# Edge softmax without the mask, with a separator row per head and index rows by transfer

### What does this kernel compute?

```python
qi, kj, vj = q[dst], k[src], v[src]
alpha = sum(qi * kj, axis=-1) / sqrt(64)
m = segment_max(alpha, dst)
ex = exp(alpha - m[dst])
denom = segment_sum(ex, dst)
out = segment_sum(ex / (denom[dst] + 1e-16) * vj, dst)
```

### Which lines change?

Each head gets 17 rows in place of 16. The 17th holds a very low score and a break, set once, which separates the heads, so the scan over row ends needs no separate column. The mask, its tables and its addition go. The ends of the forward scan and the mark sums are copied out of PSUM in one instruction, after which the four carried values are set by a strided copy. PE reads the carried rows directly from the scan's output, with a shift, and the copies of shifted rows go. The row numbers for the gathers are brought by SyncE transfers, where DVE copied them; SyncE's loads now wait for the scores of the chunk that used the buffer. The clearing of semaphores moves behind the step tables.

```diff
-R = H * T
+TD = T + 1
+R = H * TD
...
-        self.mask = sb("mask", [EP, 2 * NSTEP], BF16)
...
-            cnt.mark(dve.tensor_scalar(m2[:, 0, :], st.row[:, :], 0.0, NEG, ALU.is_lt, ALU.mult))
-            cnt.chain(dve.tensor_scalar(m2[:, 1, :], st.row[:, :], float(P - 1), NEG, ALU.is_gt, ALU.mult))
-            dve.tensor_tensor(st.mask[:, :], m2[:, 0, :], m2[:, 1, :], ALU.add)
...
-        score = sb("score", [EP, RING, H, T])
-        masked = sb("masked", [EP, H, T])
-        marks = sb("marks", [EP, 2, H, T])
+        score = sb("score", [EP, RING, H, TD])
+        marks = sb("marks", [EP, 2, H, TD])
         marksT = sb("marksT", [R, 2, EP])
         mark_sum = sb("mark_sum", [R, 2])
         fwd = sb("fwd", [R, EP])
         bwd = sb("bwd", [R, EP])
         carry_in = sb("carry_in", [R, 2])
         seg = sb("seg", [R, EP])
-        ex = sb("ex", [EP, RING, H, T])
-        row = sb("rows", [1, 5, H, T + 1])
-        before = sb("before", [1, H, T])
+        ex = sb("ex", [EP, RING, H, TD])
+        row = sb("rows", [1, 5, R + 2])
...
-                wait(sp, S["onehotT"], (k.c - RING + 1) * SPC)
+                wait(sp, S["scored"], (k.c - RING + 1) * SPC)
+                sp.dma_start(idx[:, k.ring, :], st.src[:, ds(k.c * T, T)]).then_inc(s_idx[k.ring], 16)
...
+            pool.memset(marks[:, :, :, T:TD], NEG).then_inc(S["marks_set"], 1)
...
-                        pool.wait_ge(S["idx_staged"], k.c + 1)
+                        pool.wait_ge(s_idx[k.ring], 16 * k.turn + 16)
...
+            dve.memset(score[:, :, :, T:TD], NEG)
...
-            def stage_idx(k):
-
-                dve.tensor_copy(idx[:, k.ring, :], st.src[:, ds(k.c * T, T)]).then_inc(S["idx_staged"], 1)
...
-                if s == 0:
-                    dve.wait_ge(S["scored"], (k.c + 1) * SPC)
-                    wait(dve, S["scoreT"], k.c)
-                    dve.tensor_tensor(masked[:, :, :], score[:, k.ring, :, :],
-                                      st.mask[:, ds(k.c * T, T)].unsqueeze(1).broadcast_to([EP, H, T]),
-                                      ALU.add).then_inc(S["masked"], 1)
...
-                        dve.tensor_copy(row[:, RF1, :, 0], row[:, RFO, :, T])
-                    dve.tensor_copy(row[:, RF1, :, 1:T + 1], rows3[:, 0, :, :])
-                    dve.tensor_copy(row[:, RB0, :, 0:T], rows3[:, 2, :, :])
-                    dve.tensor_copy(row[:, RF0, :, 1:T + 1], rows3[:, 1, :, :]).then_inc(S["fwd_rows"], 1)
+                    dve.tensor_copy(row[:, RF0:RB0 + 1, 1:R + 1], rows3).then_inc(S["fwd_rows"], 1)
                     dve.wait_ge(S["fwd_rows"], 3 * k.c + 1)
-                    dve.tensor_tensor_scan(flat(RFO), flat(RF0), flat(RF1), NEG, ALU.add, ALU.max
-                                           ).then_inc(S["fwd_rows"], 1)
+                    if k.within(1, NCH):
+                        dve.tensor_copy(row[:, RF1, 0:R:TD], row[:, RFO, T:R + 1:TD]).then_inc(S["fwd_rows"], 1)
+                    else:
+                        dve.memset(row[:, RF1, 0:R:TD], NEG).then_inc(S["fwd_rows"], 1)
                     dve.wait_ge(S["fwd_rows"], 3 * k.c + 2)
-                    dve.tensor_copy(before[:, :, :], row[:, RFO, :, 0:T]).then_inc(S["fwd_rows"], 1)
+                    dve.tensor_tensor_scan(row[:, RFO, 0:R + 1], row[:, RF0, 0:R + 1], row[:, RF1, 0:R + 1], NEG,
+                                           ALU.add, ALU.max).then_inc(S["fwd_rows"], 1)
...
-                    dve.tensor_copy(row[:, RB1, :, 0:T], rowb).then_inc(S["bwd_rows"], 1)
-                    dve.wait_ge(S["bwd_rows"], 3 * k.c + 1)
-                    dve.tensor_tensor_scan(flat(RBO)[:, ::-1], flat(RB0)[:, ::-1], flat(RB1)[:, ::-1], NEG,
-                                           ALU.add, ALU.max).then_inc(S["bwd_rows"], 1)
-                    dve.wait_ge(S["bwd_rows"], 3 * k.c + 2)
-                    dve.tensor_copy(before[:, :, :], row[:, RBO, :, 1:T + 1]).then_inc(S["bwd_rows"], 1)
+                    dve.tensor_copy(row[:, RB1, 1:R + 1], rowb).then_inc(S["bwd_rows"], 1)
+                    dve.wait_ge(S["bwd_rows"], 2 * k.c + 1)
+                    dve.tensor_tensor_scan(row[:, RBO, 1:R + 1][:, ::-1], row[:, RB0, 1:R + 1][:, ::-1],
+                                           row[:, RB1, 1:R + 1][:, ::-1], NEG, ALU.add, ALU.max).then_inc(S["bwd_rows"], 1)
...
-                    pe.wait_ge(S["masked"], k.c + 1)
+                    pe.wait_ge(S["scored"], (k.c + 1) * SPC)
...
-                    pe.transpose(scoreT, masked[:, :, :].rearrange("p h t -> p (h t)"), c.ident[0:EP, 0:EP])
+                    pe.transpose(scoreT, score[:, k.ring, :, :].rearrange("p h t -> p (h t)"), c.ident[0:EP, 0:EP])
...
-                    for a, col in enumerate((fwd[:, EP - 1:EP], mark_sum[:, 0:1], mark_sum[:, 1:2])):
+                    for a, col in enumerate((mark_sum[:, 0:1], fwd[:, EP - 1:EP], mark_sum[:, 1:2])):
...
-                    pe.transpose(cinT[0], before[:, :, :].rearrange("p h t -> p (h t)"), c.ident[0:1, 0:1]).then_inc(S["fwd_carry"], 1)
+                    pe.transpose(cinT[0], row[:, RFO, 0:R], c.ident[0:1, 0:1]).then_inc(S["fwd_carry"], 1)
...
-                    pe.transpose(cinT[1], before[:, :, :].rearrange("p h t -> p (h t)"), c.ident[0:1, 0:1]).then_inc(S["bwd_carry"], 1)
+                    pe.transpose(cinT[1], row[:, RBO, 2:R + 2], c.ident[0:1, 0:1]).then_inc(S["bwd_carry"], 1)
...
-        nc.clear_and_free_semaphores(used)
-        nc.all_engine_barrier()
         with ExitStack() as ectx:
             st = Steps(ectx, nc)
-            step_tables(nc, c, st, w["src"], w["dst"])
+            step_tables(nc, c, used, st, w["src"], w["dst"])
+            nc.clear_and_free_semaphores(used)
+            nc.all_engine_barrier()
```

More of the change, by code:

```diff
@@ L643, in __init__, with step_tables @@
         self.row_d = nc.dram_tensor("step_rows", (NSTEP, EG), BF16, kind="Internal").ap()
-def step_tables(nc, c, st, src, dst):
+def step_tables(nc, c, used, st, src, dst):
     with ExitStack() as ctx:
@@ L653, in sem @@
         def sem(name):
-            return ctx.enter_context(nc.semaphore("t_" + name))
+            used.append(nc.alloc_semaphore("t_" + name))
+            return used[-1]
         raw = sb("raw", [GP, 4, GC, EG], I32)
@@ L669, in step_tables @@
         pickb = sb("pickb", [GP, GC, NSTEP], BF16)
-        m2 = sb("m2", [EP, 2, 2 * NSTEP])
         stepno = sb("stepno", [SQ, SB])
@@ L851, in edge_phase @@
         pR = pS[0:1, EP:EP + 5 * R]
-        rows3 = pR[:, 0:3 * R].rearrange("p (a h t) -> p a h t", a=3, h=H)
-        rowb = pR[:, 3 * R:4 * R].rearrange("p (h t) -> p h t", h=H)
-        rowm = pR[:, 4 * R:5 * R].rearrange("p (h t) -> p h t", h=H)
+        rows3 = pR[:, 0:3 * R].rearrange("p (a r) -> p a r", a=3)
+        rowb = pR[:, 3 * R:4 * R]
+        rowm = pR[:, 4 * R:5 * R]
         exT = pX[0:EP, 0:R]
@@ L857, in edge_phase @@
         growT = pX[0:P, 136:136 + H]
-        RF0, RF1, RFO, RB0, RB1 = range(5)
+        RF0, RF1, RB0, RB1, RFO = range(5)
         RBO = RB0
         s_gath = [[sem(f"rows_in{r}_{s}") for s in range(SPC // 2)] for r in range(RING)]
-        names = ("idx_staged", "gather_go", "onehot", "onehotT", "query_rows", "prod", "scored",
-                 "masked", "marks", "scoreT", "marksT", "fwd_own", "ends", "fwd_rows", "fwd_carry", "bwd_own",
+        names = ("gather_go", "onehot", "onehotT", "query_rows", "prod", "scored",
+                 "marks_set", "marks", "scoreT", "marksT", "fwd_own", "ends", "fwd_rows", "fwd_carry", "bwd_own",
                  "starts", "bwd_rows", "bwd_carry", "segmax", "shifted", "exped", "maxrow", "exT", "ex",
@@ L867, in edge_phase @@
         S = {n: sem(n) for n in names}
+        s_idx = [sem(f"idx_in{r}") for r in range(RING)]
         s_rb = [sem(f"steprows_in{r}") for r in range(RING)]
@@ L916, in _ @@
             for a in (RF0, RF1, RB0, RB1):
-                cnt.mark(dve.memset(row[:, a, :, :], NEG))
+                cnt.mark(dve.memset(row[:, a, :], NEG))
+            dve.memset(score[:, :, :, T:TD], NEG)
             dve.wait_ge(S["link"], cnt.at)
@@ L1022, in softmax_stage @@
                     wait(dve, S["fixexp"], k.c)
-                    dve.tensor_tensor(fix[:, 0, :], row[:, RF1, :, 0], rowm[:, :, 0],
+                    dve.tensor_tensor(fix[:, 0, :], row[:, RF1, 0:R:TD], rowm[:, 0:R:TD],
                                       ALU.subtract).then_inc(S["link"], 1)
@@ L1027, in softmax_stage @@
                                              ALU.is_equal, ALU.mult).then_inc(S["fixarg"], 1)
-            def flat(a):
-                return row[:, a, :, :].rearrange("p h t -> p (h t)")
             def rescale_row(k):
@@ L1053, in body @@
                         score_sum(*nxt.step(s - 1))
-                    if s == 0 and k.within(0, NCH - RING):
-                        stage_idx(k.plus(RING))
                     if prv.step(s - 1):
@@ L1063, in body @@
                         softmax_stage(k, s)
```

(9 more changed lines are left out.)

### Where does the old version spend its time?

The page is one execution under the profiler, slowest core; times in us unless marked ns, Lnnn a source line. Parts: engine busy times, 40 slices in busy tenths (PEclk is TensorE's granted clock), DMA queues, the critical chain, the costliest instruction groups (busy, mean ns, idle before and its releaser), DMA issues. The chain is left out here.

```text
span 2708.0 us, 50917 instructions
## 1 busy us (share of the span) xinstructions
PE 2154.4 (80%) x8980; PEld 1468.0 (54%) x8981; DVE 2079.9 (77%) x6467; ACT 1316.1 (49%) x4776; POOL 1423.1 (53%) x1563
## 2 busy tenths in 40 slices
PE   7999856777877878777787778748999998388980
PEld 3444533555554555555554555537888887266760
DVE  5766436999999999999999999936878887344546
ACT  2222301767766776667766677733434343122320
POOL 2333006766666666666666666314767777244440
PEclk9999976999999999999999999978999999699995
DMA  3333106876667666666666667342222222233338
GB/s 124 119 116 118 37 27 201 234 208 193 192 195 205 201 186 195 197 199 194 190 196 198 194 190 206 104 125 83 73 62 68 67 76 59 64 94 95 102 86 290
DMA packets 196244, 390.09 MB, mean 144 GB/s; under 512 B 41501, under 2 KB 113453, under 8 KB 196065
## 3 DMA queue, kind: packets, MB, share of 16 engines
q0 software_dynamic: 97024, 259.51, 34.1%
q1 hardware_dynamic: 89962, 120.95, 13.8%
q10 hardware_dynamic: 9079, 7.96, 0.9%
HBM read 326.99 MB, written 61.11 MB: 143 GB/s over the span
## 5 line engine op out<-in xcount | busy, mean ns | idle before, releaser
L899 POOL DMA_INDIRECT e_kv<-kv_rows,e_idx x880 | 861.0, 978 | 503.9 <-ACT e_wv L1081 229.0
L1081 ACT ACTIVATE e_wv<-e_kv,e_ex 128x65 f32<-128x65 f32 x3520 | 872.0, 337 | 127.0 <-PE e_pa L1144 123.9
L1134 PE MATMUL e_pq<-slots,e_ohT 125*128 x1760 | 506.2, 412 | 70.1 <-DVE e_ohT L931 51.9
L1144 PE MATMUL e_pa<-e_wv,e_oh 128*125 128x260 f32 x1760 | 504.7, 410 | 13.7 <-ACT e_wv L1081 4.4
L1134 PEld LDWEIGHTS e_pq<-slots,e_ohT 125*128 125x128 f32 x1760 | 321.3, 198 | 222.4 <-issue 186.9
L943 DVE TENSOR_TENSOR e_prod<-e_pq,e_kv 128x512 f32<-128x512 f32 x440 | 297.9, 677 | 71.3 <-issue 52.3
L1144 PEld LDWEIGHTS e_pa<-e_wv,e_oh 128*125 128x125 f32 x1760 | 302.6, 192 | 77.9 <-ACT e_wv L1081 14.1
L949 DVE TENSOR_REDUCE e_score<-e_prod 128x8 f32<-128x512 f32 x440 | 297.4, 676 | 5.0 <-issue 3.2
L1843 POOL DMA_INDIRECT expert_rows<-m_y,m_dest x108 | 127.8, 1183 | 188.7 <-DVE m_y L1925 181.6
L964 DVE SCALAR_TENSOR_TENSOR slots<-slots,e_keep,e_pa 125x260 f32 x440 | 208.8, 475 | 13.9 <-PE e_pa L1144 7.5
L1697 PE MATMUL d_pffn<-d_W,d_fT 128*125 128x256 f32 x800 | 191.4, 389 | 0.0
(11 more groups left out here) (292 smaller groups left out, 3327.5 us busy)
## 6 DMA issues: line engine op xcount, KB each, us to landing
e_rb<-step_rows SPq DMA_DIRECT2D x55, 512.0 KB, 5.4
e_kv<-kv_rows,e_idx POOLq DMA_INDIRECT x880, 3.9
m_tk<-token_rows SPq DMA_DIRECT2D x108, 126.0 KB
kv_rows<-n_kv SPq DMA_DIRECT2D x50, 252.0 KB
f_ya<-expert_rows SPq DMA_DIRECT2D x25, 448.0 KB
n_xt<-in_x_dram SPq DMA_DIRECT2D x25, 250.0 KB
skip_rows<-n_s SPq DMA_DIRECT2D x50, 125.0 KB
mixq_rows<-n_qm SPq DMA_DIRECT2D x50, 125.0 KB
```

What stands on the lines that cost most here:

```text
L899: pool.indirect_dma_start(out=kv[:, k.ring, s, j, :], out_offset=None, in_=kv_d[:, :], in_offset=bass.IndirectOffsetOnAxis(ap=idx[:, k.rin ...
L1081: m = act.activation(w4[:, j, h, :], kv[:, k.ring, s, j, D + h * VH:D + (h + 1) * VH], ACT.Copy, scale=ex[:, k.ring, h, 2 * s + j:2 * s + ...
L1134: m = pe.matmul(pq[s % 2][0:EP, j * D:(j + 1) * D], ohT[:, s % OR, j, :], c.slots[:, ds(n + 1, 1), 0:D].rearrange("p a d -> p (a d)"), sta ...
L1144: m = pe.matmul(pa[s % 2][0:P, 0:SLOT], oh[:, s % OR, j, :], wv[:, k.place(s), j, :], start=j == 0, stop=j == 1)
```

### How fast was the old version?

| | |
|---|---|
| time, median of 3 (lowest, highest) | 2703.62 us (2701.97, 2707.28) |
| profiled execution, its span | 2709.7 us, 2708.0 us |
| mean granted clock of TensorE | 0.938 |
| busy over the span | PE 80%, DVE 77%, POOL 53%, ACT 49% |
| table phase | about 361 to 417 us |
| edge phase | about 417 us to a little over 1760 us |

### What was expected?

The prediction took DVE's gapless instruction stream in the edge phase to bound the kernel. From 2703.6 us it took 42 for the chunks and 2 for the mask passes, added 1 for the first gather: about 2661, range 2647 to 2680.

### Faster or slower?

New time over old: 0.9852, so faster.

The kernel after takes 2664.09 us (median of 4 runs, 2661.51 to 2666.45); the kernel before took 2703.3 us beside it (median of 4, 2701.97 to 2707.28). The ratio is 0.9852 with a 95% interval of 0.9835 to 0.9869: 1.5% or 39.2 us faster. The profiled execution took 2666.08 us, its span 2664.4 us. The profiled execution of the kernel before took 2709.7 us, above all four of those times, so the two traces differ by a little more than the medians do.

What follows compares the result with a forecast made beforehand.

Steps and rivals of the forecast that it cites:

- DVE sets the pace and has no gap within a chunk: Edge phase: DVE, busy 835 of 900 us, limits the chunk, so work leaving its stream should shorten it.
- The copies of shifted rows take 0.27 us each from the stream: Edge chunk, behind both scans: each removed copy saves 0.27 us, as the product starts earlier and overlaps the scan's end.
- Mask addition 0.14, index copy 0.08: Edge chunk, DVE: removing the mask addition saves 0.14 us, moving the index copy to SyncE an estimated 0.08.
- The joined copy of the row ends brings nothing: Edge chunk, before the forward scan: wide copy, wait, small copy, wait take about 0.58 us, like the four copies.
- 0.76 us a chunk, 42 us: Edge phase: total forecast saving in DVE's stream, 0.76 us per chunk, 42 us for 55 chunks.
- Table phase 2 us less, first gather 1 to 2 us later: Before the edge phase: three mask passes go, about 2 us; first gather's transfer wait costs about 1 or 2 us once.
- The carried rows reach PE sooner: Edge chunk, PE: its separate waits for the carried rows end earlier; no size given.
- The way to a slower kernel, PE or the gathers becoming the limit: Edge phase: PE or late gathers limit, longer copy chain adds 0.3 us a chunk; about 2710 us; chance of slower 0.03.

### Why was the prediction right, and which terms it left out?

The forecast was 2661 us within 2647 to 2680, by a shorter DVE stream; measured were 2664.09 us, 1.5% under the 2703.3 us of the kernel before. The main cause is DVE's occupied time in the edge phase: with all that had left DVE's edge loop put back as work that nobody reads, and every wait between engines as in the changed kernel, the kernel took 2700.84 us. With only the two copies behind the row scans put back, unread, it took 2696.86 us. The kernel before took 2708.14 us beside these two, 4.8 us more than beside the changed kernel, so these times are good to some 5 us; in the traces the same stretch of the edge phase takes 1253.7 us in the changed kernel, 1290.6 with the two copies, 1294.6 with all of it and 1297.3 before the change. Point by point:

- *DVE sets the pace and has no gap within a chunk.* Right. Between 700 and 1600 us DVE stood still for 47.1 us at 13 heads of the loop in the changed kernel, and waited 1.8 us for another engine. Over 54 chunks, from the first chunk's closing subtraction to the last's, the trace shrinks from 1297.29 to 1253.66 us, 43.6 us, the whole difference of the spans (2708.0 and 2664.4 us); by the medians the gain is 39.2 us.
- *The copies of shifted rows take 0.27 us each from the stream.* Right in kind, with a slip in the sum: the forecast's own figures, 0.23 us from the scan's end to the product's start (1108.37 to 1108.60) and 0.07 of overlap, add to 0.30. Measured were 0.294 and 0.300 us a chunk: 0.196 for the copy from start to start and 0.10 for the end of the scan, which the next product can now overlap. Put back unread, both copies lengthen the chunk by 0.67 us. These two copies are the largest part of the gain.
- *Mask addition 0.14, index copy 0.08.* Measured 0.135 and 0.094 us.
- *The joined copy of the row ends brings nothing.* Right: 0.575 us before, 0.591 after. The three copies ahead of the last, with no wait behind them, cost 0.07 to 0.13 us each; the joined one pays for its width (0.35 us for 204 columns) and for one more wait.
- *0.76 us a chunk, 42 us.* The chunk became 0.854 us shorter. The listed terms give 0.81 as measured; the products and the transposed one-hots give 0.12 more, unforeseen. That is in the loop's 45 chunks. The nine chunks outside the loop saved 0.58 us each, so 0.854 for all of them would be too much.
- *What took some back.* The loop's head, which the forecast left out: DVE stands still 3.4 us at each head before the change and 3.6 us after, so the last step with the head grows by 0.08 us a chunk, about 4 us in all. The trace shows nothing that DVE waited for there, and what sets the length was not tried. The Trainium skill, "Runtime: NRT & Kernel Launch", section "Instruction fetch mechanics", says a taken branch to a target outside the fetched window forces a fetch before execution can go on; no run here shows that this is such a case.
- *Table phase 2 us less, first gather 1 to 2 us later.* Right in kind: the three mask passes had taken 2.15 us. The first gather waited 2.65 us for the index transfer and started 2.77 us into the edge phase, where it had been 1.90; the first product started 11.63 us into it, where it had been 9.81. In all it started only 0.25 us sooner, where the forecast had kept 1 us. These are single executions: one of the changed kernel with DVE's index copies, without the masks too, began its edge phase at 417.71 us, as late as the kernel before (417.60).
- *The carried rows reach PE sooner.* True but worth nothing: with PE reading the copies, so that it waited some 0.2 us longer at each of the two transposes, the kernel took 2695.77 us, against 2696.86 with the same copies unread. A wait of that size at PE is covered.
- *The way to a slower kernel, PE or the gathers becoming the limit.* It did not come: DVE stayed at 831 us of 900, PE rose to 731 and POOL to 604. With DVE copying the row numbers again in place of the transfers the kernel took 2665.2 us, not to be told from 2664.09.

The terms that were too small or missing (the slip in the copies, the 0.12 us in products and one-hots, the loop's head, the smaller gain outside the loop) nearly cancel. That the total came out within about 3 us is in part luck; that DVE's stream would give its time back, and the size of each removed piece, is not. The last microseconds of the total are not supported by anything: later phases, which no edit touches, differ by some microseconds between executions (from the last chunk's subtraction to the end of the span it is 948.8 us in the changed kernel and 944.7 with all work put back unread).

The Trainium skill, "Perfetto Trace Analysis", section "Per-instruction lifecycle: what the profiler-reported window actually captures", says that DVE's reported time runs from the start of its arithmetic to the write's acknowledgement. The rows agree in the main: next to each other, instructions overlap by about 0.07 us, and an instruction that waits for the one before starts 0.03 to 0.04 us after its end. One pair differs: the product behind the small copy waits for nothing of it, and yet starts 0.01 to 0.02 us after the copy's end. So a copy of 0.18 us that waits for its scan takes 0.03 + 0.18 + 0.02 us and the 0.07 of overlap that the scan and the product would have had, 0.30 us of the stream.

### What carries over to other kernels?

Where one in-order engine has no gap, cost an instruction by the distance from start to start, and count the overlap that a wait in front of it or behind it destroys; a tiny copy that waits for the instruction before it cost 0.30 us here, three copies in a row with no wait between them 0.07 to 0.13 us each. To tell occupied time from a dependency chain, put the removed work back with nobody reading it. Ending a step in the instruction that others wait for, with nothing behind it, lets the next independent instruction start before it is done.

### What was not expected?

- DVE's stand-still at the head of the edge loop differs between kernels that should not differ there: 3.4 us a turn in the kernel before, 3.6 after, 3.35 with the two unread copies, 3.24 with all work put back unread, 4.35 with DVE's index copies. What sets it was not tried.
- The eight transposed one-hots (256 columns from bf16) took 2.25 to 2.52 us a chunk across the six kernels, though the instruction is the same; single ones last 0.33 to 0.59 us. The traces show when. Between 540 and 1600 us, over all six kernels, 360 of 2113 lasted more than 0.40 us, and each of the 360 ran while a gather instruction of GpSimd was in progress: it started 0.47 to 0.65 us after the gather instruction did, or 0.08 to 0.09 us ahead of it. There were 53 such long ones in the kernel before and 26 after, which goes with the 0.067 us a chunk that they gave to the change. A few short ones start at such distances too. This is a coincidence in time; no run separated the two. A short one and a long one, from the kernel with the two unread copies:

```profile
1105.19 0.95 POOL L899 DMA_INDIRECT e_kv<-kv_rows,e_idx  x1 [0.30 <-issue]
1106.04 0.34 DVE L932 TENSOR_SCALAR e_ohT<-e_rb,lane 125x256 f32<-125x256 bf16 x1
...
1111.62 0.95 POOL L899 DMA_INDIRECT e_kv<-kv_rows,e_idx  x1 [0.30 <-issue]
1112.18 0.50 DVE L932 TENSOR_SCALAR e_ohT<-e_rb,lane 125x256 f32<-125x256 bf16 x1
```
